# Query and key weights of the first layer in column halves, and a new order of work on ScalarE

### What does this kernel compute?

```python
x = x + _L0_attn_ref(_layernorm(x, axis=-1), L0_attn_w_qkv, L0_attn_b_qkv, L0_attn_w_out, L0_attn_b_out)
# in it:
qkv = hidden_states @ w_qkv + b_qkv
qkv = qkv.reshape(B, S, NH, 3 * HD).transpose(0, 2, 1, 3)
q, k, v = jnp.split(qkv, 3, axis=-1)
scores = jnp.einsum('bhqd,bhkd->bhqk', q, k) / np.sqrt(HD)
```

### What does the change do?

The query and key weights (of both layers) are laid out by column halves: half 0 holds all rows of columns 0 to 255, which is all that column groups 0 and 1 read. The loads are issued in the order L000 L010 L001 L011 L020 L021. ScalarE copies T0 and T1 first; L001 now stands behind P00, L011 behind P01, and L020 and L021 behind Z000. VectorE makes the lower parts of L000 and L010, GpSimd those of L001 and L011. TensorE does P00 P10 P01 P11 where it did P10 P00 P11 P01, with four H in place of one ahead of them.

```diff
--- before.py
+++ after.py
@@ -100,17 +100,17 @@
 PLANS = {
     "attn0": {
         "PE": """
-T0 T1 H P10 P00 P11 P01 Z000 Z001 Z010 Z100 Z101 Z110 S00 Z111 P12 S01 P02 S10 R00 Z011 Z020 B000 P03 V1 R01
+T0 T1 H H H H P00 P10 P01 P11 Z000 Z001 Z010 Z100 Z101 Z110 S00 Z111 P12 S01 P02 S10 R00 Z011 Z020 B000 P03 V1 R01
 Z021 S11 Z120 Z121 B001 R10 S20 V0 B010 R11 S21 B011 B100 W00 R20 W01 Z030 B101 Z031 B110 B111 P13 W10 W11 Z130
 R21 B200 B201 Z131 S30 B210 B211 S31 R30 W20 W21 B300 R31 O0 B301 B310 B311 W30 W31 O1 O2 O3
 """.split(),
         "ACT": """
-L000 L010 L011 T0 T1 L020 L001 L021 P10 P00 P11 P01 Z000 L030 L031 c0 Z101 Z110 Z111 P12 P02 R00 Z020 L041 P03
+T0 T1 L000 L010 P00 L001 P10 P01 L011 P11 Z000 L020 L021 L030 L031 c0 Z101 Z110 Z111 P12 P02 R00 Z020 L041 P03
 L040 Z021 R01 Z120 L050 B000 B001 R10 B010 R11 B011 B100 R20 Z030 B101 B110 B111 Z031 P13 C0 Z130 B200 B201 R21
 Z131 B210 B211 c1 R30 L080 R31 B300 B301 B310 B311 C1 C2 L090 C3 L110 L100 L101 L111
 """.split(),
         "DVE": """
-N T0 T1 L000 L001 P10 P00 P11 P01 Z001 Z010 Z100 L030 S00 S01 P12 P02 Z011 L031 L051 S10 P03 V1 S11 Z121 L060
+N T0 T1 L000 L010 P00 P10 P01 P11 Z001 Z010 Z100 L030 S00 S01 P12 P02 Z011 L031 L051 S10 P03 V1 S11 Z121 L060
 S20 V0 L070 L061 L071 Q0 S21 P13 C0 Q1 S30 S31 L081 Q2 C1 C2 Q3 C3 L091 A
 """.split(),
     },
@@ -188,7 +188,7 @@
     },
     "program": {
         "Pool": """
-I M N0 L010 L011 K L020 L021 B0 C0 C1 N1 L120 L121 L130 L131 N2 S N3 L140 L141 L150 L151 L160 L161 B1 N4 N5 L170
+I M N0 K L001 L011 L020 L021 B0 C0 C1 N1 L120 L121 L130 L131 N2 S N3 L140 L141 L150 L151 L160 L161 B1 N4 N5 L170
 L180 L171 L181 G L270 L271 L280 L281
 """.split(),
     },
@@ -248,6 +248,9 @@
         n = 4 * KC * H
         self.w_hi = self.wreg[:, 0:n].rearrange("p (w c n) -> p w c n", w=4, c=KC)
         self.w_lo = self.wreg[:, n:2 * n].rearrange("p (w c n) -> p w c n", w=4, c=KC)
+        n = 2 * KC * H
+        self.qk_hi, self.qk_lo = (self.wreg[:, at:at + n].rearrange("p (w h c n) -> p w h c n", w=2, h=2, c=KC)
+                                  for at in (0, 2 * n))
         f8 = self.freg[:, :].bitcast(FP8)
         self.mlp8 = f8
         self.w_gate = f8[:, 0:KC * 2 * HID].rearrange("p (c n) -> p c n", c=KC)
@@ -468,10 +471,10 @@
 
     xr = dram["x"].rearrange("(i p) d -> i p d", p=P)
 
-    def load(n):
+    def load(n, parts=range(2)):
         name, at, w = LOADS[n]
         source = dram[name][at[0], at[1]] if name == "attn_w" else dram[name][at]
-        for part in range(2):
+        for part in parts:
 
             if n >= SLOTS and w == LOADS[n - SLOTS][2]:
                 sp.wait_ge(*converted(s, n - SLOTS, part))
@@ -490,8 +493,10 @@
 
     for i in range(NT):
         sp.dma_start(m.x[:, i, :], xr[i]).then_inc(s.x_in[i], 16)
-    for n in range(SLOTS):
-        load(n)
+    for part in range(2):
+        for n in range(2):
+            load(n, [part])
+    load(2)
     sp.dma_start(m.bias_qk[:, :, :], dram["attn_bqk"]).then_inc(s.bias_in, 16)
     sp.dma_start(m.bias_v[:, :, :], dram["attn_bv"].partition_broadcast(P)).then_inc(s.bias_in, 16)
     sp.dma_start(m.bias_o[:, :, :], dram["attn_bo"].partition_broadcast(P)).then_inc(s.bias_in, 16)
@@ -687,13 +692,12 @@
             if g == 0:
                 for t in ("T0", "T1"):
                     wait_fill(t)
-            cols = slice(g * P, (g + 1) * P)
+            half, cols = g // 2, slice(g % 2 * P, (g % 2 + 1) * P)
+            if g % 2 == 0:
+                pe.wait_ge(*converted(s, a.weights + w, half))
             for c in range(KC):
-                if g == 0 and c % (KC // 2) == 0:
-
-                    pe.wait_ge(*converted(s, a.weights + w, c // (KC // 2)))
-                for n, (stat, mov) in enumerate(three(m.w_hi[:, w, c, cols], m.w_lo[:, w, c, cols], m.yt_hi[:, c, :],
-                                                      m.yt_lo[:, c, :])):
+                for n, (stat, mov) in enumerate(three(m.qk_hi[:, w, half, c, cols], m.qk_lo[:, w, half, c, cols],
+                                                      m.yt_hi[:, c, :], m.yt_lo[:, c, :])):
                     ins = nc.tensor.matmul(bank[:, 0:S], stat, mov, start=(c == 0 and n == 0),
                                            stop=(c == KC - 1 and n == 2))
         elif item[0] == "V":
@@ -1723,8 +1727,12 @@
     def rows(w):
         return w.reshape(w.shape[0] // P, P, w.shape[1]).transpose(1, 0, 2)
 
+    def column_halves(w):
+        return w.reshape(P, KC, 2, H // 2).transpose(0, 2, 1, 3)
+
     def kinds(w):
-        return np.stack([rows(w[:, k * H:(k + 1) * H]).reshape(P, KC * H) for k in range(4)])
+        four = [rows(w[:, k * H:(k + 1) * H]) for k in range(4)]
+        return np.stack([(column_halves(x) if k < 2 else x).reshape(P, KC * H) for k, x in enumerate(four)])
 
     def by_kind(w):
         return w.reshape(w.shape[0], H // HD, 3, HD).transpose(0, 2, 1, 3).reshape(w.shape[0], 3 * H)
```

### What did one profiled run look like?

The page is one execution under the profiler, slowest core; times in us unless marked ns, Lnnn a source line. Parts: engine busy times, 40 slices in busy tenths (PEclk is TensorE's granted clock), DMA queues, the critical chain, the costliest instruction groups (busy, mean ns, idle before and its releaser), DMA issues.

```text
span 383.4 us, 6649 instructions; the slowest of 8 cores (377.5 to 383.4 us)
## 1 busy us (share of the span) xinstructions
PE 323.9 (84%) x2664; PEld 216.6 (56%) x2680; DVE 248.9 (65%) x430; ACT 191.2 (50%) x292; POOL 84.6 (22%) x68
## 2 busy tenths in 40 slices
PE   2289699879497848999899898934999999999996
PEld 2267466443486347766465232433868677876773
DVE  2357589847829772776858987695146596754563
ACT  1645477748038662336737877311147547535330
POOL 5491001006910059300000000094000000006500
PEclk9999899989889896999999999985999999999999
DMA  7989989694500007800000000026502646761001
GB/s 167 339 230 300 279 251 300 209 251 191 206 2 0 3 0 246 257 2 2 1 2 2 0 2 1 2 82 174 239 2 84 188 143 246 251 203 42 2 0 55
DMA packets 10846, 47.46 MB, mean 124 GB/s; under 512 B 1584, under 2 KB 1584, under 8 KB 10816
## 3 DMA queue, kind: packets, MB, share of 16 engines
q1 hardware_dynamic: 10816, 47.04, 38.6%
HBM read 45.64 MB, written 0.52 MB: 120 GB/s over the span
## 4 chain that ended last, share of the span: by engine, by line
PE 63%; DVE 18%; DMA 7%; ACT 5%; POOL 3%; issue 2%; SPq 1%; ACTq 0%; DVEq 0%; POOLq 0%
PE bank L1507 20%; PE bank L1520 9%; PE bank L671 5%; DVE sb_y L594 4%; DMA sb_stage<-mlp_w 4%; PE bank L1311 4%; PE bank L697 4%; PE bank L775 3%; DMA sb_stage<-attn_w 3%; PE bank L1127 2%; POOL sb_wreg L464 2%; PE bank L788 2%; PE bank L611 2%; PE bank L1306 2%; PE bank L1115 2%
## 5 line engine op out<-in xcount | busy, mean ns | idle before, releaser
L464 POOL TENSOR_TENSOR sb_wreg<-sb_stage,sb_wreg 128x1024 bf16<-128x1024 f32 (+1 forms) x16 | 38.2, 2408 | 100.8 <-ACT sb_wreg L442 100.8
L1507 PE MATMUL bank<-sb_yhi_reg,sb_freg 128*128 128x256 bf16 x256 | 47.4, 282 | 6.1 <-DVE sb_ylo_reg L1585 6.1
L442 ACT CAST sb_wreg<-sb_stage 128x1024 bf16<-128x1024 f32 (+1 forms) x28 | 33.4, 1229 | 21.2 <-DMA sb_stage<-attn_w 12.1
L1507 PE MATMUL bank<-sb_ylo_reg,sb_freg 128*128 128x256 bf16 x128 | 36.1, 282 | 0.0
L600 POOL TENSOR_TENSOR sb_rstd<-sb_var,sb_neghalf 128x2 f32<-128x2 f32 x6 | 4.2, 697 | 137.0 <-DVE sb_var L591 137.0
L1507 PE MATMUL bank<-sb_yhi_reg,sb_wreg 128*128 128x256 bf16 x192 | 33.8, 273 | 0.0
L697 PE MATMUL bank<-sb_yhi_reg,sb_wreg 128*128 128x256 bf16 x128 | 25.8, 295 | 7.5 <-DVE sb_ylo_reg L867 7.2
L1507 PEld LDWEIGHTS bank<-sb_yhi_reg,sb_freg 128*128 128x128 bf16 x256 | 25.9, 101 | 10.9 <-DVE sb_ylo_reg L1585 6.5
L617 PE MATMUL bank<-sb_ident,sb_y 128*128 128x128 f32 x32 | 7.6, 392 | 22.5 <-DVE sb_y L594 22.5
L1507 PE MATMUL bank<-sb_ylo_reg,sb_wreg 128*128 128x256 bf16 x96 | 26.2, 273 | 0.0
L1555 ACT ACTIVATE sb_work<-bank 128x256 f32<-128x256 f32 x28 | 10.6, 380 | 30.9 <-PE bank L1507 30.9
(11 more groups left out here) (186 smaller groups left out, 734.2 us busy)
## 6 DMA issues: line engine op xcount, KB each, us to landing
sb_stage<-moe_w SPq DMA_DIRECT2D x28, 768.0 KB, 6.7
sb_stage<-mlp_w SPq DMA_DIRECT2D x16, 768.0 KB, 9.9
sb_stage<-attn_w SPq DMA_DIRECT2D x16, 512.0 KB, 8.4
sb_x<-x SPq DMA_DIRECT2D x2, 256.0 KB, 3.2
sb_bias_v<-attn_bv SPq DMA_DIRECT2D x1, 512.0 KB, 11.0
sb_bias_o<-attn_bo SPq DMA_DIRECT2D x1, 512.0 KB, 13.1
sb_selreg<-ctx SPq DMA_DIRECT2D x1, 512.0 KB, 14.1
sb_ct<-ctx_t SPq DMA_DIRECT2D x1, 512.0 KB, 9.1
```

The source lines that it names most:

```text
L442: nc.scalar.copy(there[0], whole).then_inc(s.hi[n], 1)
L464: nc.gpsimd.tensor_tensor(there[1], whole, there[0], ALU.subtract).then_inc(s.lo[n % SLOTS][part], 1)
L1507: ins = nc.tensor.matmul(bank[t % 2][:, 0:S], w[which][:, c, :], y[:, c, :], start=(c == 0 and k == 0), stop=(c == KC - 1 and k == 2))
```

### How fast was the old version?

| what | value |
|---|---|
| median of 3 runs | 385.49 us (384.25 to 385.83) |
| span of the profiled execution (slowest core) | 383.4 us; cores 377.5 to 383.4 |
| PE / PEld / DVE / ACT / POOL busy | 84% / 56% / 65% / 50% / 22% |
| chain that ended last | PE 63%, DVE 18%, DMA 7%, ACT 5%, POOL 3% |
| of it, waits for mlp_w / attn_w loads | 4% / 3% |

### Did it help?

The edit cost 1.8% of the run time.

The changed kernel took 392.28 us (median of 4 runs, 391.13 to 392.96) against 384.89 us before: a ratio of 1.0176, with a 95% interval of 1.0144 to 1.0209, so it is slower by 7.4 us. The profiled execution has a span of 391.2 us on its slowest core (384.9 to 391.2 over the cores). One run of the kernel before that was timed beside the experiments (410.18 us) fell into a slower state of the chip, with a lower granted clock on four cores of one die, and is left out of every median here.

A forecast was written before the change was run, and what follows sets the result against it. The stretch up to Z000 was taken as bound by weights, then biases. Z000 some 7.5 us later, less about 2 us at VectorE's wait, gave about +5.5 us on 385.49, or 391.0 us, range 388.0 to 394.5.

The forecast's parts named there:

- The biases still land at 20.98 us: Start of kernel: biases stand behind the same six weight halves, so ScalarE's first projection copy still waits until 20.98.
- P01 can run only after L001 is converted, P11 only after L011: Projections: P01 waits for L001's conversion, to 24.6, P11 for L011's; Z000 starts at 31 to 33.5, some 7.5 us later.
- The two invented waits: Before P01 and P11: ScalarE's upper part, 1.04 us, then GpSimd's lower part, 2.1 us, of L001 and of L011.
- The clock: TensorE's later projections: 1.3 us, or twice that if the clock has dropped, so P01 ends at 26 to 27.2.
- About 2 us are given back at VectorE's wait for the feed-forward half: VectorE's 3.65 us wait shrinks by about 2 us: slot freed near 38 to 39, shorter queue, landing at 46 to 47.
- The other side, biases in by 16 us and the time stays at 385.5: Were biases in by 16, L001 and L011 convert in time for Z000 at about 24.5; chance of the same time 0.06.
- Nothing later waits for a load, so the rest reaches the end: Later chain: nothing there waits for a load, so about +5.5 us on 385.49 reaches the end.

### Why the prediction held in its number and failed in its steps

**The main cause, as measured.** Two parts of the change cost about 3 us each, through the same wait of ScalarE for the biases. First, the loads issued in the order L000 L010 L001 L011 moved more slowly, at half the rate between 8 and 10 us (154 to 174 GB/s a core, 326 to 389 before), so that the biases queued behind them let ScalarE go on at 25.7 us instead of 21.2. With the old order of issue put back alone, that was 21.4 and the kernel took 388.2 us, 4.4 above the kernel before beside it (383.9), where the whole change was 7.4 above (392.3 against 384.9). The new order alone in the kernel before cost less, 2.2 us (386.1; the interval of its ratio, 1.0000 to 1.0092, reaches down to no change). Second, ScalarE's conversions of L001, L011, L020 and L021 were put behind that wait. GpSimd then ended L021 near 39 us instead of 24.5, and the feed-forward half that goes into the same slot (L051) held VectorE up by a mean of 2.8 us, with everything 8 us later. With the four conversions put ahead of the wait alone, the kernel took 388.4 us, 4.3 above the kernel before beside it (384.1). Both edits together were not run, so their sum is not measured. In neither run, but for one core, did TensorE get back the clock that it lost in the wait (below); what that is worth in the time no run shows.

**Where the 8 us of the stage went** (means of eight cores). ScalarE's first copy of a projection came 4.4 us later; from it to the first spread product (Z000) it took 5.7 us instead of 3.9; from there to the first score product 4.6 in both; from there to the first exponential of the attention 18.5 instead of 16.7. Together the first exponential moved by 8.1, from 46.4 to 54.5. In all eight kernels that were timed, the two compared and six with one thing changed, the median time less this start is 337.3 to 338.8 us, so nothing behind it gave any of it back.

**The biases still land at 20.98 us: wrong.** This is the step that failed. The prediction took the landing from the bytes queued ahead, which did not change. The rate did. The new order of issue put alone into the kernel before moved the first copy from 21.2 to 24.1. Neither the earlier load of L030 nor the memsets on GpSimd did it: with the old order of issue and that early load the copy was at 21.4, and with the memsets moved back the cores still moved only 160 to 190 GB/s. For scale, the Trainium skill, "DMA: Bandwidth & Descriptors", Specifications, puts a core's share of its memory at about 358 GB/s; the old order was near that in these two microseconds, 326 to 389, and the new one at half. Why alternating between two matrices is slower than reading one after the other stays open, and one core of 48 escaped it.

**P01 can run only after L001 is converted, P11 only after L011: wrong, and readable in the code.** Half 0 holds columns 0 to 255, and both column groups 0 and 1 lie in it; the first readers of the second halves are P12 and P02. In the trace P01 starts at 27.22 while GpSimd works on L001 until 29.77. The two invented waits, each for an upper part (1.04 us) and a lower part (2.1 us), added 6.3 us; the late biases and the low clock, which the sum did not have or had as a doubt, really cost 4.4 and 1.8. So the first spread product, Z000, was forecast for 31 to 33.5 and came at 31.4. Two errors offset each other, and the good number is luck and says little for the argument.

**The clock: named as a doubt, and it came true.** TensorE idled from 18 to 27 us; the granted clock fell to 0.50, the 1.2 GHz level, and the projections P01 and P11 took 2.5 us each instead of 1.3. With idle matmuls in the wait, Z000 came 3.7 us after the first copy on the five cores that kept a clock of 1.00 and 5.4 to 6.1 us after it on the other three.

**About 2 us are given back at VectorE's wait for the feed-forward half: wrong.** The wait grew from a mean of 2.1 to 2.8 us. The prediction did see that the slot is freed near 38 to 39 (38.8 measured, mean of eight cores) and that VectorE would be there some 7.5 us later than before (7.1 measured). Mis-sized was the landing, an estimate of 46 to 47 us, 5 us later than before: VectorE got the half at 47.4 on average instead of 39.6, 7.8 us later, and on the slowest core at 48.88 instead of 41.44. With the four conversions ahead of the wait, and so the slot freed by 25 us, the wait was gone.

**The other side, biases in by 16 us and the time stays at 385.5: near in its number, for another reason.** With the 8 KB bias of the query and key loaded first, the copy was at 16.2 and the kernel took 386.3 us, 2.5 above the kernel before beside it. Z000 came at 19.9, not at 24.5, and the trace shows its lead lost where ScalarE then waited 7.30 us for a half of the output weights.

**Nothing later waits for a load, so the rest reaches the end: right**, by the nearly constant 337.3 to 338.8 us above. The forecast was 391.0 us, or 5.5 more than before; measured were 392.3 and 7.4 more. Of the 1.9 us between, Z000 took off 1.2 (6.3 later instead of 7.5, means of eight cores) and VectorE's wait added 2.7 (0.7 longer instead of 2 shorter); the rest is not accounted for.

### What carries over to other kernels?

Before work is moved behind another item in an engine's fixed list, look at what that item waits for: here ScalarE idled 12.31 us ahead of four conversions, all of which the order with them first had done by 22.2 us, 3 us before the biases were in (25.0, mean), and a load of 9 us waited for the slot that the last two free. When the order of transfers changes, do not carry over a landing time by bytes queued; take the rate in the first windows as unknown until it is measured. And read which columns an instruction takes before a wait is charged to it.

### What did the runs show of the hardware that was not expected?

- The same six half loads, of 512 KB each, moved at 315 to 393 GB/s a core between 8 and 10 us in the two kernels in which both halves of one matrix followed each other, and at 152 to 215 on 47 of the 48 cores of the six in which halves of two matrices alternated. The 48th, in the run with idle matmuls in the wait, moved 358, and its first copy was at 22.1: the order makes the slow rate likely, not certain. The queue showed it too: the issue of the six loads took 3.6 to 5.0 us over the cores of the kernel before and 6.5 to 7.0 over those of the kernel after, and 3.59 on the core that escaped.
- VectorE's two passes that write the normalised tokens took 1.00 us in all, and 2.63 with a GpSimd memset of 1.80 us beside them (slowest core); with the memset moved away they took 1.00 again. The Trainium skill, "SBUF — State Buffer", SBUF: two separate sides, says that VectorE, in the modes that use a second port pair, shares that pair with GpSimd as an exclusive lock, so that the loser stands for the whole instruction; the traces agree (2.63 - 1.00 = 1.63, against 1.80). The same section says that a compute instruction cannot slow a DMA; the run with the memsets moved agrees, as its loads were as slow (160 to 190 GB/s between 8 and 10 us).
- Idle matmuls in TensorE's wait left the clock at 1.00 on the five cores whose first copy was at 22.1 to 24.3 us, while on the three whose copy was at 25.3 to 25.7 it fell to 0.50 before the projections or at their start, and they took 5.4 to 6.1 us instead of 3.7 to Z000.
